# One coordinate of the layer-normed rows is made to carry other numbers, in the first experts and in the second attention

## The chip, the cores and the metric

One Trainium2 chip, all 8 cores, one program on each. The time of a run is device microseconds of the slowest core. Cores 0 to 3 are on one die, 4 to 7 on the other. Every core computes the first attention and the first experts for all 2048 rows, and then the second attention and the second experts for its own 256 rows.

## The reference, cut to what matters

```python
x = L0_attn_x                                   # (1, 2048, 128)
x = layernorm(x + attention0(x))                # 16 heads of 8, a band of +-128 keys
x = layernorm(x + experts0(x))                  # 8 experts, hidden 512, the best 2 of each row
x = layernorm(x + attention1(x))                # 16 heads of 64, causal
x = layernorm(x + experts1(x))                  # 32 experts and a shared one
# layernorm has no scale and no offset: (x - mean) / sqrt(var + 1e-5)
# experts0: out = sum_k weight_k * (gelu(x @ w1[e_k] + b1[e_k]) @ w2[e_k] + b2[e_k])
# attention1: softmax(q k^T / 8 under a causal mask) v, with q, k, v = x wq^T, x wk^T, x wv^T, and then wo
```

The mean of a layer-normed row is zero, so its 128 coordinates sum to zero: coordinate 0 is minus the sum of the other 127. With `w` a weight matrix, `x @ w` is therefore the same as `x[1:] @ (w[1:] - w[0])`, and coordinate 0 is free to carry something else.

## The kernel before, in words

Each core works in stages, and within a stage every engine runs a list of instructions written in order, with semaphore waits between engines. Five engines matter: TensorE (PE), VectorE (DVE), ScalarE (ACT), GpSimd (POOL), and SyncE (SP), which only issues transfers. A product of two float32 matrices that has to be exact enough is made of three products of float32r parts: high by high, high by low, low by high (the function `product`, lines 854 to 858). ScalarE makes the high part by a copy that rounds, VectorE or GpSimd the low part by a subtraction.

**First attention** (`layer0_attention`). The order of all engines is a list of steps, `layer0_steps`: four groups of four heads, g = 0 to 3, and for each group 16 tiles of keys, kb = 0 to 15. The steps of the last group also prepare the first experts' weights. SyncE issues, once the third group's scores are made, the small tables (`Experts0Weights.small`, lines 205 to 209), then `raw1` (2 MB, the eight experts' w1 with the 128 input coordinates on the partitions, line 213) and `raw2` (2 MB, w2, line 214). ScalarE copies expert e's w1 to its high part right behind the exponentials of kb = 7 + e (line 220), and GpSimd subtracts the low part (line 225).

**Between the two** ScalarE and VectorE finish the layer norm of the rows, the rows are stored to DRAM in two halves (`x_rows`, lines 918 and 921), TensorE transposes them (line 964) and makes the router's logits, and VectorE sorts the pairs of row and expert into 39 tiles of 128 rows. Then GpSimd gathers rows by an indirect transfer, up to NG = 6 tiles ahead.

**First experts** (`layer0_experts`, lines 1010 to 1065 for TensorE). For each tile n with its expert e:

- `gathered`: the tile is transposed (line 1008), and split in a high part (ScalarE, line 1108) and a low part (VectorE, line 1240).
- `up`: four products of 128x512: first the bias, as `which` (row e of a table picked by ones) by `b_tab` (line 1017), and then the three of x by w1 (lines 1018 to 1020).
- ScalarE applies gelu (line 1114), TensorE turns the result (line 1027), ScalarE and VectorE split it (lines 1120, 1244).
- `down`: the bias again (line 1034), then w2 by the high and the low part (lines 1038, 1042). VectorE adds the two halves (line 1254), and GpSimd scatters the tile by an indirect transfer (line 954).

**Second attention** (`layer1_attention`). The core's queries of all 16 heads are folded with wq and wk into `qk`, 128 coordinates by 16 tiles of 256 columns; the keys are then the rows themselves, transposed. The order is that of `layer1_steps`. The 16 tiles go in 8 turns of 512 columns, in the order 1, 0, 2, 3, ... 7; turn m takes 2(m + 1) units of one tile of 128 keys, 72 in all. A unit is

- `scores`: the three products of keys by qk (lines 856 to 858, called from line 1607), a fourth that adds minus the row's maximum (`ones_bf` by `shift`, bfloat16, line 1608), and a mask where the tile is the row's own (line 1611);
- ScalarE's exponential into `probs` (line 1674), and GpSimd's sum over the tiles into `total` (lines 1541, 1544);
- `sums`, two units later: the rows by `probs`, one float32 product (line 1621), which the profile lists as two matmuls.

Ahead of a turn `rows` makes its scores once more with high parts only (lines 1584, 1586), VectorE takes their maximum (line 1706), and a `shift` step turns the maxima by a transpose (line 1595) and puts them in place (line 1719). Behind a turn a `denominator` step makes the column sums of `total` by a product with ones (line 1629), VectorE takes the reciprocal (line 1726), and `mix` multiplies (line 1730). The banks and buffers that hold engines together are two banks for `rows`, three for `scores`, two for the sums, and NPB = 5 buffers of `probs`. At u = 30 GpSimd also casts the second experts' owner table (line 1455). Behind the last unit come the head products (lines 1639, 1646) and the layer norm.

**Second experts** follow (`layer1_experts`).

## Time and profile before

| what | value |
|---|---|
| median of 3 runs | 746.95 us (746.69 to 747.16) |
| the profiled execution's own time | 747.48 us |
| span of its slowest core (core 3), first to last instruction | 745.7 us |
| spans of cores 0 to 3 | 744.6, 744.8, 741.7, 745.7 us |
| spans of cores 4 to 7 | 722.5, 719.9, 720.6, 719.2 us |
| busy in core 3's span: PE, DVE, ACT, POOL | 613.7, 425.6, 346.7, 283.4 us |

The profiled execution took 747.48 us, of which the span is 745.7 us; the 1.8 us around it are the start and the end of the program. All rows shown below are of core 3. Times in them are microseconds from the start of the span, unless a mean is marked as ns.

### The profile page before, as it was taken

What the parts mean: (1) busy time and instruction counts of PE and PEld (TensorE: products, weight loads), DVE (VectorE), ACT (ScalarE), POOL (GpSimd) and SP (SyncE); (2) the same over time, 40 slices, a digit from 0 to 9 for tenths busy, and PEclk for the clock granted to TensorE, in tenths of its full rate; (3) what the DMA queues carried; (4) which work ended last, traced back from release to release, by engine and by line L of the source; (5) the groups of instructions that cost most, each with busy time, mean ns of one, the idle gap of its engine ahead of it and who ended that gap; (6) DMA issues with size and microseconds to landing.
All of it is one profiled execution on the core that took longest, in us unless ns stands there. A gap on an engine that the chain in (4) does not pass through costs nothing. (4 is left out here: it accounts for less than half of the span.)

```text
span 745.7 us, 11028 instructions; the slowest of 8 cores (719.2 to 745.7 us)
## 1 busy us (share of the span) xinstructions
PE 613.7 (82%) x3464; PEld 420.7 (56%) x3464; DVE 425.6 (57%) x1270; ACT 346.7 (46%) x755; POOL 283.4 (38%) x326
## 2 busy tenths in 40 slices
PE   4695999989999986518888987546999999999796
PEld 1464656646666643506777876525555555556585
DVE  5069757966889953686333443377576655222323
ACT  2643568657756668653333433256222222233642
POOL 6000222322334349115546554200334565664351
PEclk9868899999999999558989899856899999999898
DMA  4202000200110330511111115318100000000000
GB/s 98 56 4 54 1 1 1 58 1 2 23 36 1 122 131 0 136 40 33 40 34 43 37 40 33 100 35 301 67 1 0 1 0 2 0 1 1 0 1 7
DMA packets 19930, 28.69 MB, mean 38 GB/s; under 512 B 2370, under 2 KB 14148, under 8 KB 19108
## 3 DMA queue, kind: packets, MB, share of 16 engines
q1 hardware_dynamic: 17380, 22.89, 10.8%
q0 software_dynamic: 2496, 5.12, 3.4%
q8 instruction: 30, 0.49, 0.3%
q14 instruction: 24, 0.20, 0.1%
HBM read 20.07 MB, written 3.74 MB: 32 GB/s over the span
## 5 line engine op out<-in xcount | busy, mean ns | idle before, releaser
L651 DVE CUSTOM_DVE_ANT_0 ps<-ps,const 128x384 f32<-128x384 f32 (+1 forms) x256 | 133.5, 563 | 33.3 <-PE ps L492 32.5
L600 ACT ACTIVATE a_probs<-ps 128x384 f32<-128x384 f32 (+1 forms) x256 | 110.4, 484 | 67.2 <-PE ps L510 66.1
L1544 POOL TENSOR_TENSOR a_total<-a_total,a_probs 128x512 f32<-128x512 f32 (+1 forms) x64 | 77.4, 1209 | 60.1 <-ACT a_probs L1674 59.6
L510 PE MATMUL ps<-a_q_st,a_k_own 128*128 128x384 f32 (+1 forms) x256 | 93.9, 388 | 5.1 <-DVE a_row_max L651 5.0
L1674 ACT ACTIVATE a_probs<-ps 128x512 f32<-128x512 f32 x72 | 41.3, 574 | 121.3 <-PE ps L1608 95.4
L492 PE MATMUL ps<-a_k_own,a_q_st 128*128 128x384 f32 (+1 forms) x256 | 88.9, 369 | 9.5 <-DMA a_k_own<-a_k_st 4.8
L431 POOL TENSOR_SCALAR_AFFINE_SELECT a_probs<-a_probs 128x512 f32<-128x512 f32 x60 | 40.1, 668 | 129.6 <-ACT a_probs L600 129.6
L1621 PE MATMUL ps<-a_probs,x 128*128 128x512 f32 (+1 forms) x144 | 70.6, 574 | 0.0
L510 PEld LDWEIGHTS ps<-a_q_st,a_k_own 128*128 128x128 f32 x256 | 47.9, 192 | 38.8 <-ACT a_probs L600 25.8
L1706 DVE TENSOR_REDUCE a_row_max<-ps 128x1 f32<-128x512 f32 (+3 forms) x80 | 47.5, 607 | 37.2 <-PE ps L1584 24.0
L435 POOL TENSOR_SCALAR_AFFINE_SELECT a_probs<-a_probs 128x512 f32<-128x512 f32 x60 | 38.6, 643 | 70.6 <-ACT a_probs L600 70.6
L492 PEld LDWEIGHTS ps<-a_k_own,a_q_st 128*128 128x128 f32 x256 | 49.2, 197 | 23.3 <-ACT a_vT L570 7.5
L1244 DVE TENSOR_TENSOR f_hT_lo<-ps,f_hT_hi 128x512 fp32r<-128x512 f32 x39 | 26.9, 691 | 56.5 <-ACT f_hT_hi L1120 42.3
L954 POOL DMA_INDIRECT z_rows<-f_out,f_target x39 | 38.4, 985 | 54.5 <-DVE f_out L1254 49.2
L526 PE MATMUL ps<-a_probs,a_v_pv 128*32 128x256 f32 (+2 forms) x704 | 53.6, 402 | 6.2 <-POOL a_probs L435 4.0
L1114 ACT ACTIVATE f_hid<-ps 128x512 f32<-128x512 f32 x39 | 23.3, 599 | 73.4 <-PE ps L1020 51.0
L942 POOL DMA_INDIRECT f_x_in<-x_rows,f_source x39 | 39.5, 1013 | 37.0 <-DVE f_owner L1230 26.8
L1584 PE MATMUL ps<-a_x_hi,a_qk_hi 128*128 128x512 f32 (+3 forms) x80 | 44.8, 570 | 7.4 <-DVE a_row_max L1706 5.9
L856 PE MATMUL ps<-a_qk_hi,a_x_hi 128*128 128x512 f32 x72 | 47.0, 653 | 0.8 <-DVE a_shift L1719 0.8
L1726 DVE RECIPROCAL a_rec<-ps 128x512 f32<-128x512 f32 x8 | 26.9, 3357 | 35.9 <-PE ps L1629 35.9
L651 DVE DVE_READ_ACCUMULATOR2_ANT a_row_max<- 128x1 f32 x256 | 35.6, 139 | 0.0
L1038 PE MATMUL ps<-f_w,f_hT_hi 128*128 x156 | 28.9, 309 | 3.5 <-ACT f_hT_hi L1120 3.5
(299 smaller groups left out, 1298.0 us busy)
## 6 DMA issues: line engine op xcount, KB each, us to landing
f_w<-in_ffn SPq DMA_DIRECT2D x2, 3328.0 KB, 19.6
a_k_own<-a_k_st SPq DMA_DIRECT2D x16, 256.0 KB, 4.4
f_raw<-in_w SPq DMA_DIRECT2D x2, 2048.0 KB, 14.3
f_rows<-z_rows SPq DMA_DIRECT2D x8, 256.0 KB, 5.3
x<-in_x SPq DMA_DIRECT2D x4, 256.0 KB, 7.2
x_rows<-x SPq DMA_DIRECT2D x2, 512.0 KB, 4.0
f_x_in<-x_rows,f_source POOLq DMA_INDIRECT x39
z_rows<-f_out,f_target POOLq DMA_INDIRECT x39
```

Source lines behind the costliest of these rows:

```text
L431: nc.gpsimd.affine_select(out=pr[:, :, 0:P], in_=pr[:, :, 0:P], compare_op=ALU.is_gt, fill=0.0, base=0, pattern=[[0, G0], [1, P]], channel ...
L492: nc.tensor.matmul(bank[:, 0:(hi_t - lo + 1) * P], q_st[:, g % QB0, t * P:(t + 1) * P], k_own[:, b, a, lo * P:(hi_t + 1) * P], start=True, ...
L510: nc.tensor.matmul(ps[:, score_bank(u), (lo - kb + 1) * P:(hi_t - kb + 2) * P], k_own[:, b, a, kb * P:(kb + 1) * P], q_st[:, g % QB0, lo * ...
L526: last = nc.tensor.matmul(ps[quadrant(a), OUT_BANK + o % 2, u % TB * P:(v % TB + 1) * P], v_pv[:, b, kb, a, :], probs[:, (g * T + kb) % PB ...
L600: nc.scalar.activation(probs[:, (g * T + kb) % PB0, a, cols], ps[:, score_bank(u), cols], ACT.Exp, scale=SCALE0).then_inc(s_exp, 1)
L651: nc.vector.tensor_tensor_reduce(out=sc, in0=sc, in1=chip.const[:, CONST_MASK + (lo - t + 1) * P:CONST_MASK + (hi_t - t + 2) * P], scale=1 ...
L856: nc.tensor.matmul(out, w_hi, x_hi, start=start, stop=False, **kw)
L1544: nc.gpsimd.tensor_tensor(sums, sums, probs[:, u % NPB, lo:], ALU.add).then_inc(s_total, 1)
L1584: last = nc.tensor.matmul(ps[:, n % ROW_BANKS, 0:width], queries, x_hi[:, keys], start=True, stop=not diag)
L1621: nc.tensor.matmul(ps[:, MIX_BANK + m % 2, lo:], chip.x[:, kt, :], probs[:, n % NPB, lo:], start=kt == 0, stop=n == last_unit(m), skip_gro ...
L1674: nc.scalar.activation(probs[:, u % NPB, lo:], ps[:, SCORE_BANK + u % SCORE_BANKS, lo:], ACT.Exp, scale=SCALE1).then_inc(s_exp, 1)
L1706: nc.vector.reduce_max(row_max[:, t * HALVES1 + half, piece:piece + 1], ps[:, n % ROW_BANKS, 0:width], AX.X).then_inc(s_max, 1)
```

## The change

In the first experts the bias product of `up` goes. The rows are stored and gathered with 1 in coordinate 0, and row 0 of each expert's w1 holds the bias b1. The other 127 rows have w1's row 0 subtracted. For this SyncE loads `raw1` in two halves of four experts, each by three transfers: rows 1 to 127 of w1, the bias into row 0, and w1's row 0 copied to all 128 partitions (`first`, in the place of `raw2`). VectorE makes the subtraction, expert by expert, in the first attention's last group behind the scores of kb = 6 + e, with a column of constants that is 0 in row 0 and -1 below. ScalarE's copy to the high part waits for it, and `raw2` is loaded when all eight are done. The rows are stored in one transfer, when they have been transposed and GpSimd has put the ones in place; GpSimd puts the old coordinate back after the first six gathers. The wait for the bias rows (`which`) moves from `up` to `down`.

In the second attention coordinate 0 of the transposed rows is 1, wk has its coordinate 0 subtracted (VectorE, in the tile loop of the first experts), and minus the maximum is written into row 0 of `qk_hi`; the fourth product of `scores` goes. The maxima are turned by four products of one row each in place of one transpose. In the sums, coordinate 0 of the rows is 1 as well, so that row 0 of the sums is the denominator: GpSimd's `total` goes, VectorE copies row 0 (1x512) and TensorE spreads it to all partitions. wv has its coordinate 0 subtracted (from a transfer that copies it to all partitions). The one float32 product of `sums` becomes three float32r products. For these the rows are split into `rows_hi` and `rows_lo` while qk is made, ScalarE makes each exponential twice (rounded into `p_hi`, and in full into one of NRAW = 2 buffers of `probs`), and GpSimd subtracts them (`p_lo`). The sums follow three units behind in place of two, and a turn's denominator comes right behind the scores of the fourth unit after it. The layer norm's semaphores of the last two stages are shared.

```diff
+        self.first = at("first", [P, N0, F0], self.W1)
...
     def sync(self, sp):
         io = self.chip.io
-        sp.dma_start(self.raw1[:, :, :], io["w1_0"]).then_inc(self.s_raw, 16)
-        sp.dma_start(self.raw2[:, :, :, :], io["w2_0"]).then_inc(self.s_raw2, 16)
+        for half in range(2):
+            of = slice(half * N0 // 2, (half + 1) * N0 // 2)
+            sp.dma_start(self.raw1[1:P, of, :], io["w1_0"][1:P, of, :]).then_inc(self.s_raw[half], 16)
+            sp.dma_start(self.raw1[0:1, of, :], io["bias0"][of, 0:F0].rearrange("(o n) f -> o n f", o=1)).then_inc(self.s_raw[half], 16)
+            sp.dma_start(self.first[:, of, :], io["w1_0"][0:1, of, :].to_broadcast([P, N0 // 2, F0])).then_inc(self.s_raw[half], 16)
+
+    def second(self, sp):
+        sp.wait_ge(self.s_centred, N0)
+        sp.dma_start(self.raw2[:, :, :, :], self.chip.io["w2_0"]).then_inc(self.s_raw2, 16)
+
+    def vector(self, dve, e):
+
+        if e % (N0 // 2) == 0:
+            dve.wait_ge(self.s_raw[e // (N0 // 2)], 48)
+        self.chip.nc.vector.scalar_tensor_tensor(out=self.raw1[:, e, :], in0=self.first[:, e, :], scalar=self.chip.const[:, CONST_NPREV + 1:CONST_NPREV + 2],
+                                                 in1=self.raw1[:, e, :], op0=ALU.mult, op1=ALU.add).then_inc(self.s_centred, 1)
 
     def scalar(self, act, e):
 
-        if e == 0:
-            act.wait_ge(self.s_raw, 16)
+        act.wait_ge(self.s_centred, e + 1)
...
                 experts.sync(sp)
+                experts.second(sp)
...
+                    elif what == "scores" and g == NG0 - 1 and n % G0 == G0 - 1 and n // G0 - EXPERTS_AT + 1 in range(N0):
+                        experts.vector(dve, n // G0 - EXPERTS_AT + 1)
...
-                sp.dma_start(stored[:, 0:EARLY, :], chip.x[:, 0:EARLY, :]).then_inc(s_stored, 16)
-                sp.wait_ge(s_x, T - EARLY - POOLED)
-                sp.wait_ge(s_x_pool, POOLED)
-                sp.dma_start(stored[:, EARLY:T, :], chip.x[:, EARLY:T, :]).then_inc(s_stored, 16)
+                sp.wait_ge(s_first, 2)
+                sp.dma_start(stored, chip.x[:, :, :]).then_inc(s_stored, 16)
...
-                pool.wait_ge(s_stored, 32)
+                pool.wait_ge(s_xT_ps, NC)
+                nc.gpsimd.tensor_copy(x_first[:, :], chip.x[:, :, 0]).then_inc(s_first, 1)
+                pool.wait_ge(s_first, 1)
+                nc.gpsimd.memset(chip.x[:, :, 0:1], 1.0).then_inc(s_first, 1)
+                pool.wait_ge(s_stored, 16)
                 pool.wait_ge(s_found, SOURCE)
                 for n in range(NG):
                     gather(n)
+                nc.gpsimd.tensor_copy(chip.x[:, :, 0], x_first[:, :]).then_inc(s_first, 1)
...
                 def up(n, e):
                     h, b = ps[:, UP_BANK + n % 2, :], n % NXB
-                    pe.wait_ge(s_which, n + 1)
                     pe.wait_ge(s_lo_x, n + 1)
                     if n >= 2:
                         pe.wait_ge(s_hid, n - 1)
                     hi, lo = (w[:, bass.ds(e, 1), :].rearrange("p a f -> p (a f)") for w in (w1_hi, w1_lo))
-                    nc.tensor.matmul(h, which[:, n % NOB, :], b_tab[:, 0:F0], start=True, stop=False)
-                    nc.tensor.matmul(h, xT_hi[:, b, :], hi, start=False, stop=False)
+                    nc.tensor.matmul(h, xT_hi[:, b, :], hi, start=True, stop=False)
                     nc.tensor.matmul(h, xT_hi[:, b, :], lo, start=False, stop=False)
...
-                    nc.tensor.matmul(o[:, 0:E], which[:, n % NOB, :], b_tab[:, F0:F0 + E], start=True, stop=False, skip_group_check=True)
+                    pe.wait_ge(s_which, n + 1)
+                    nc.tensor.matmul(o[:, 0:E], which[:, n % NOB, :], b_tab[:, :], start=True, stop=False, skip_group_check=True)
...
+                    if n in WK_AT:
+                        weights.vector(dve, WK_AT.index(n))
+                dve.wait_ge(s_first, 3)
...
-        dividing = turn > 0 and kt == min(DENOMINATOR_AT, ORDER1[turn] * CHUNK_TILES + 1)
+        dividing = u == last_unit(divided) + SUMS_BEHIND1 + 1
         if dividing:
-            steps.append(("denominator", turn - 1))
+            steps.append(("denominator", divided))
+            divided += 1
...
-SUMS_BEHIND1 = 2
+SUMS_BEHIND1 = 3
...
+        pairs = slice(part * PAIRS1 // 4, (part + 1) * PAIRS1 // 4)
+        nc.vector.tensor_tensor(self.wk[:, pairs, :], self.wk[:, pairs, :],
+                                self.wk_first[:, pairs].unsqueeze(2).to_broadcast([P, PAIRS1 // 4, E]), ALU.subtract).then_inc(self.s_wk, 1)
...
-        NPB = 5
+        NPB, NLOW, NRAW = 5, 4, 2
...
+                sp.wait_ge(s_own, 2)
+                sp.dma_start(wv_first, io["wv1"][0:1, :].to_broadcast([P, H1 * D1])).then_inc(s_first, 16)
                 later.sync(sp)
...
-                    sums = total[:, m % 2, lo:]
-                    if kt == 0:
-                        if m >= 2:
-                            pool.wait_ge(s_den, m - 1)
-                        nc.gpsimd.tensor_copy(sums, probs[:, u % NPB, lo:]).then_inc(s_total, 1)
-                    else:
-                        pool.wait_ge(s_total, u)
-                        nc.gpsimd.tensor_tensor(sums, sums, probs[:, u % NPB, lo:], ALU.add).then_inc(s_total, 1)
+                    if u >= NLOW:
+                        pool.wait_ge(s_pv, u + 1 - NLOW)
+                    nc.gpsimd.tensor_tensor(p_lo[:, u % NLOW, lo:], probs[:, u % NRAW, lo:], p_hi[:, u % NPB, lo:].bitcast(F32), ALU.subtract).then_inc(s_p_lo, 1)
...
-                        nc.tensor.transpose(ps[0:BLOCKS1, DEN_BANK, 0:P // 2].bitcast(BF16), neg_max[:, n % SHIFTS1, :], ident_bf[:, :]).then_inc(s_negT, 1)
+                        for b in range(BLOCKS1):
+                            last = nc.tensor.matmul(ps[0:1, DEN_BANK, b * P:(b + 1) * P], neg_max[:, n % SHIFTS1, b:b + 1], ident_bf[:, :], start=True, stop=True)
+                        last.then_inc(s_negT, 1)
...
-                        product(nc, to[:, lo:], x_hi[:, tile(kt)], x_lo[:, tile(kt)], hi, low, stop=False)
-                        last = nc.tensor.matmul(to[:, lo:], ones_bf[:, :], shift[:, m % SHIFTS1, :, :].rearrange("p b q -> p (b q)")[:, lo:],
-                                                start=False, stop=not masked)
+                        last = product(nc, to[:, lo:], x_hi[:, tile(kt)], x_lo[:, tile(kt)], hi, low, stop=not masked)
...
-                        nc.tensor.matmul(ps[:, MIX_BANK + m % 2, lo:], chip.x[:, kt, :], probs[:, n % NPB, lo:], start=kt == 0,
-                                         stop=n == last_unit(m), skip_group_check=True).then_inc(s_pv, 1)
+                        if kt % TB == 0:
+                            pe.wait_ge(s_rlo, kt // TB + 1)
+                        to, slot = ps[:, MIX_BANK + m % 2, lo:], n % NPB
+                        nc.tensor.matmul(to, rows_hi[:, kt, :], p_hi[:, slot, lo:], start=kt == 0, stop=False, skip_group_check=True)
+                        nc.tensor.matmul(to, rows_lo[:, kt, :], p_hi[:, slot, lo:], start=False, stop=False, skip_group_check=True)
+                        pe.wait_ge(s_p_lo, n + 1)
+                        nc.tensor.matmul(to, rows_hi[:, kt, :], p_lo[:, n % NLOW, lo:], start=False, stop=n == last_unit(m), skip_group_check=True).then_inc(s_pv, 1)
...
-                        pe.wait_ge(s_total, last_unit(n) + 1)
+                        pe.wait_ge(s_den_sb, n + 1)
                         pe.wait_ge(s_shift, shifted_before(n))
                         if n:
                             pe.wait_ge(s_rec, n)
-                        nc.tensor.matmul(ps[:, DEN_BANK, :], ones, total[:, n % 2, :], start=True, stop=True).then_inc(s_den, 1)
+                        nc.tensor.matmul(ps[:, DEN_BANK, :], ones[0:1, :], den[:, n % 2, :], start=True, stop=True).then_inc(s_den, 1)
...
+                    if n < NC:
+                        if n == 0:
+                            act.wait_ge(s_ones, 1)
+                        nc.scalar.activation(rows_hi[:, n * TB:(n + 1) * TB, :], chip.x[:, n * TB:(n + 1) * TB, :], ACT.Copy).then_inc(s_rhi, 1)
...
-                        act.wait_ge(s_total, u + 1 - NPB)
-                    nc.scalar.activation(probs[:, u % NPB, lo:], ps[:, SCORE_BANK + u % SCORE_BANKS, lo:], ACT.Exp, scale=SCALE1).then_inc(s_exp, 1)
+                    if u >= NRAW:
+                        act.wait_ge(s_p_lo, u + 1 - NRAW)
+                    nc.scalar.activation(p_hi[:, u % NPB, lo:], ps[:, SCORE_BANK + u % SCORE_BANKS, lo:], ACT.Exp, scale=SCALE1)
+                    nc.scalar.activation(probs[:, u % NRAW, lo:], ps[:, SCORE_BANK + u % SCORE_BANKS, lo:], ACT.Exp, scale=SCALE1).then_inc(s_exp, 1)
...
+                    if n % 2:
+                        tiles = slice(n // 2 * TB, (n // 2 + 1) * TB)
+                        dve.wait_ge(s_rhi, n // 2 + 1)
+                        nc.vector.tensor_tensor(rows_lo[:, tiles, :], chip.x[:, tiles, :], rows_hi[:, tiles, :].bitcast(F32), ALU.subtract).then_inc(s_rlo, 1)
...
-                        if n >= SHIFTS1:
-                            dve.wait_ge(s_st, last_unit(n - SHIFTS1) + 1)
-                        negT = ps[0:BLOCKS1, DEN_BANK, 0:P // 2].bitcast(BF16)
-                        wide = [BLOCKS1, BLOCKS1, P]
-                        nc.vector.tensor_tensor(shift[0:BLOCKS1, n % SHIFTS1, :, :], negT.unsqueeze(1).to_broadcast(wide),
-                                                chip.const[0:BLOCKS1, CONST_IDENT:CONST_IDENT + BLOCKS1].unsqueeze(2).to_broadcast(wide),
-                                                ALU.mult).then_inc(s_shift, 1)
+                        cols = slice(ORDER1[n] * BANK, (ORDER1[n] + 1) * BANK)
+                        nc.vector.tensor_copy(flat(qk_hi[:, :, :, :])[0:1, cols], ps[0:1, DEN_BANK, :]).then_inc(s_shift, 1)
+                        if n == 1:
+                            dve.wait_ge(s_first, 16)
+                            nc.vector.tensor_tensor(wv[:, :], wv[:, :], wv_first, ALU.subtract).then_inc(s_wv, 1)
+                    elif what == "sums" and n == last_unit(UNITS1[n][0]):
+                        m = UNITS1[n][0]
+                        dve.wait_ge(s_pv, n + 1)
+                        dve.wait_ge(s_wv, 1)
+                        if m >= 2:
+                            dve.wait_ge(s_den, m - 1)
+                        nc.vector.tensor_copy(den[:, m % 2, :], ps[0:1, MIX_BANK + m % 2, :]).then_inc(s_den_sb, 1)
```

## Rows read from the trace of the kernel before

**Rows 1.** Busy time by stage: stretch, length, five engines, PEclk, DMA share, GB/s.

```profile
270.00:304.00 34.00, 22.54 (x188) 12.57 (x185) 13.31 (x52) 26.36 (x62) 22.94 (x30) 0.96 0.00 0
338.50:474.20 135.70, 115.89 (x701) 100.83 (x701) 60.81 (x168) 50.92 (x116) 72.14 (x73) 0.91 0.19 37
522.00:560.00 38.00, 34.81 (x142) 20.65 (x143) 25.30 (x39) 7.74 (x15) 13.43 (x14) 0.94 0.09 34
560.00:657.00 97.00, 94.26 (x347) 52.82 (x346) 48.83 (x63) 26.00 (x45) 54.52 (x48) 1.00 0.00 1
657.00:682.00 25.00, 25.00 (x87) 13.51 (x86) 4.05 (x2) 7.55 (x13) 17.34 (x14) 1.00 0.00 0
```

**Rows 2.** Timeline of SyncE, the issue of the load of w1.

```profile
252.20 0.43 SPq L213 DMA_DIRECT2D f_raw<-in_w  x1
```

**Rows 3.** Busy time in 4 us stretches while w1 and w2 load, columns of rows 1.

```profile
256.00:260.00 4.00, 4.00 (x26) 3.03 (x25) 2.98 (x11) 1.95 (x5) 1.22 (x2) 1.00 0.98 336
260.00:264.00 4.00, 3.62 (x23) 1.96 (x21) 3.93 (x18) 2.35 (x7) 1.23 (x3) 1.00 0.99 299
264.00:268.00 4.00, 3.47 (x33) 1.91 (x33) 2.95 (x11) 2.62 (x8) 1.53 (x3) 1.00 0.92 371
```

**Rows 4.** Timeline of ScalarE, copies of w1 (experts 0, 4) and of w2.

```profile
273.44 0.64 ACT L220 ACTIVATE f_w_hi<-f_raw 128x512 fp32r<-128x512 f32 x1
...
284.77 0.64 ACT L220 ACTIVATE f_w_hi<-f_raw 128x512 fp32r<-128x512 f32 x1
...
312.82 4.25 ACT L1072 ACTIVATE f_w<-f_raw 128x512 fp32r<-128x512 f32 x8
```

**Rows 5.** Groups by line, 330 to 340 us, VectorE: xcount, busy us, mean ns.

```profile
L1259 DVE SCALAR_TENSOR_TENSOR f_b_tab<-f_b_hi,const,f_bias 128x640 fp32r<-128x640 f32 x1 | 0.9, 879 | 0.0
```

**Rows 6.** Timeline of TensorE, the first experts: one tile's start to the next tile's.

```profile
350.14 0.47 PE L1017 MATMUL ps<-f_b_tab,f_which 128*128 128x512 f32 x1
...
350.45 0.39 PE L1018 MATMUL ps<-f_w_hi,f_xT_hi 128*128 x1
...
350.68 0.40 PE L1019 MATMUL ps<-f_w_lo,f_xT_hi 128*128 x1
...
352.68 0.45 PE L1017 MATMUL ps<-f_b_tab,f_which 128*128 128x512 f32 x1
```

**Rows 7.** Groups by line, 338.5 to 474.2 us, TensorE and GpSimd.

```profile
L1017 PE MATMUL ps<-f_b_tab,f_which 128*128 128x512 f32 x39 | 20.0, 513 | 8.7 <-issue 4.2 <-DVE f_which L1236 2.3 <-ACT f_hid L1114 2.1
...
L954 POOL DMA_INDIRECT z_rows<-f_out,f_target x38 | 37.5, 986 | 54.2 <-DVE f_out L1254 49.2 <-issue 5.0
L942 POOL DMA_INDIRECT f_x_in<-x_rows,f_source x35 | 34.9, 996 | 9.4 <-issue 9.4
```

**Rows 8.** Timeline of TensorE, the second attention: one unit of the last turn.

```profile
673.39 0.79 PE L856 MATMUL ps<-a_qk_hi,a_x_hi 128*128 128x512 f32 x1
...
674.26 0.40 PE L858 MATMUL ps<-a_qk_hi,a_x_lo 128*128 128x512 f32 x1
674.50 0.39 PE L1608 MATMUL ps<-a_shift,a_ones_bf 128*128 128x512 bf16 x1
674.72 1.02 PE L1621 MATMUL ps<-a_probs,x 128*128 128x512 f32 x2
675.18 0.79 PE L856 MATMUL ps<-a_qk_hi,a_x_hi 128*128 128x512 f32 x1
```

**Rows 9.** Groups by line, 657 to 679 us, GpSimd and ScalarE.

```profile
L1544 POOL TENSOR_TENSOR a_total<-a_total,a_probs 128x512 f32<-128x512 f32 x12 | 15.4, 1284 | 6.5 <-ACT a_probs L1674 6.3
...
L1674 ACT ACTIVATE a_probs<-ps 128x512 f32<-128x512 f32 x12 | 7.2, 597 | 15.2 <-PE ps L1608 13.9 <-PE ps L1611 1.3
```

**Rows 10.** Groups by line and form, 522 to 560 us, VectorE.

```profile
L1706 DVE TENSOR_REDUCE a_row_max<-ps 128x1 f32<-128x512 f32 x16 | 10.9, 682 | 4.8 <-PE ps L1584 4.7
L1726 DVE RECIPROCAL a_rec<-ps 128x512 f32<-128x512 f32 x2 | 6.7, 3356 | 2.1 <-PE ps L1629 2.1
```

**Rows 11.** Timeline of GpSimd, the second experts' owner table.

```profile
598.87 3.10 POOL L1455 CAST f_owner<-f_w 128x1664 fp32r<-128x1664 f32 x2
```

More of the change, by code:

```diff
@@ L1478, in layer1_attention @@
         neg_max = sb("a1_neg_max", [P, SHIFTS1, BLOCKS1], BF16)
-        shift = sb("a1_shift", [P, SHIFTS1, BLOCKS1, P], BF16)
-        probs = sb("a1_probs", [P, NPB, BANK])
-        total = sb("a1_total", [P, 2, BANK])
+        probs = sb("a1_probs", [P, NRAW, BANK])
+        p_hi, p_lo = sb("a1_p_hi", [P, NPB, BANK], F32R), sb("a1_p_lo", [P, NLOW, BANK], F32R)
+        spare = chip.y[:, 3 * TQ:3 * TQ + 2 * TB, :]
+        spread, wv_first, den = spare[:, 0:T // TB, :], spare.rearrange("p t e -> p (t e)"), spare[0:1, :, :].rearrange("p (b t) e -> p b (t e)", b=2)
         rec = sb("a1_rec", [P, 2, BANK])
@@ L1895, in layer1_experts @@
         with nc.Block() as block:
-            own_norm(chip, block, "f1", False)
+            own_norm(chip, block, own, 1)
         with nc.Block() as block:
```

117 lines of the change are left out of this document (71 added, 46 removed).

## The prediction

> **What bounds the kernel now.** I first read the busy time by stage, to see which engine fills each stage that the change touches [rows 1]. The second attention is TensorE's: it is busy for 34.8 of 38 us, then 94.3 of 97, then all of 25, at a granted clock of 0.94 to 1.00 (2.4 GHz). VectorE has 25.3 of those first 38 us, so it has little room there and ample room later. The first experts are TensorE's only in part: 115.9 of 135.7 us. Their 39 tiles take 3.48 us each on average, yet an undisturbed tile runs from 350.14 to 352.68, 2.54 us [rows 6]. The other 37 us are interruptions, in which ScalarE or VectorE comes late. In the end of the first attention (270 to 304 us) no engine is full, and DMA is idle. Then I read the timelines for the price of one matmul, and last the loads of the first experts' weights, since the change alters their shape and puts a wait on them in VectorE's queue.
>
> **The first experts' bias.** Each tile loses one 128x512 product. Such products start 0.23 us apart (350.45 and 350.68) [rows 6], and 39 x 0.23 = 9.0 us. Waiting before that product cost another 2.3 us for `which` [rows 7], which `down` now wants much later. Against it: GpSimd issues two indirect transfers a tile, of 986 and 996 ns, with 9.4 us of issue time over 35, or 0.27 each. That is 2 x 1.26 = 2.52 us a tile, as long as TensorE's 2.54. Gathers run six tiles ahead and GpSimd catches up during interruptions, so I let it take 1 us, and count none of the 2.3, since part of it is VectorE being late anyway. **Minus 8 us**; bounds minus 1 (GpSimd paces every tile) and minus 11.
>
> **The centring of w1.** Eight VectorE instructions of 128x512: the same form took 879 ns at 640 columns [rows 5], so 0.70 each, 5.6 us in a stretch where VectorE is busy for 13.3 of 34 us [rows 1]. They cost nothing if their data are there. The data are the question. The load of w1 is issued at 252.20 [rows 2], and ScalarE wants expert 0 at 273.44 and expert 4 at 284.77 [rows 4]. Before, the 4 MB of w1 and w2 passed together. Now each half is 127 rows of 8 KB (1.04 MB), one row of bias, and 1.05 MB of copies of row 0 on 128 partitions. The bytes before expert 4 can start are as many as before. But 127 is a prime: sixteen engines, or eight, four or two, cannot have equal shares of 127 rows. The trace has no load with such a count, so I bound it. With even shares, at 299 to 371 GB/s [rows 3], the 4.2 MB of both halves take 11 to 14 us and land by 267, before 273.44, and the cost is nothing. With all 127 rows on one engine the rate is a sixteenth per engine at its busy share: 371/(16 x 0.92) = 25.2 GB/s, 336/(16 x 0.98) = 21.4, 299/(16 x 0.99) = 18.9 [rows 3].
>
> I take one engine, because equal shares of 127 rows leave no other count, and 25.2 GB/s, because that row is nearest to a memory which the other fifteen engines leave alone. A half then needs 1.04 MB/25.2 = 41.3 us, and 2.6 us for that engine's sixteenth of the copies: 43.9 us. The first half lands at 296 us, 23 us too late for expert 0. The second lands at 252.2 + 87.8 = 340.0; with 0.7 us of centring ScalarE copies expert 4 at 340.7, not 284.77: **plus 56 us**. The first wait lies inside this. At 21.4 GB/s it is 71, at 18.9 it is 85.
>
> This wait stands in VectorE's queue. Behind it are the last group's outputs, and with them the banks that TensorE transposes into; ScalarE's exponentials stand behind its own copy of w1, and GpSimd's masks behind those. So all engines stop, nothing else is in flight, and the rest of the stage follows unshortened. TensorE restarts twice at the lower clock (PEclk 0.50, or 1.2 GHz, is seen wherever it idled long): plus 2, bounds 0 and 4.
>
> The Trainium skill has a rule on this: DMA: Bandwidth & Descriptors, section "Why a DMA increments its semaphore by 16 and not by 1". A transfer uses the largest number of engines up to 16 that divides the outermost count on both sides, and it names 127 partitions as a case of one engine. By this rule the sum is the one above; without it, the load is free and the sum is the first rival's.
>
> `raw2` is now issued when all eight are centred. Experts 0 to 4 took 2.8 us each (273.44 to 284.77), so expert 7 comes 8.5 us behind expert 4, and 2 MB need 6 to 7 us at the rates of [rows 3]. ScalarE wants w2 28 us behind expert 4 (312.82 against 284.77) [rows 4], so some 12 us of cover are left; without it the load would cost its 7. The later store of the rows is covered by the router's sort, for which GpSimd's first gather waits in any case; without that cover it would cost some 4 us, 1 MB at those rates. Four centrings of wk (128x256, under 0.5 us each) lie in VectorE's 75 idle us of the tile loop [rows 1].
>
> **The second attention.** In the last turn a unit takes 675.18 - 673.39 = 1.79 us [rows 8]. Float32r and bfloat16 products start 0.24 us apart (674.26, 674.50, 674.72). Four of them are 0.94, so the float32 product of the sums costs 0.85. After: six float32r products, 6 x 0.235 = 1.41. That saves 0.38 us for 64 wide units and half for 8 narrow ones: 25.8 us. What comes off:
>
> - The others keep up narrowly. ScalarE makes two exponentials of 0.60 us a unit, and GpSimd one subtraction, 1.28 us by the form of `total` [rows 9], against TensorE's 1.41. Two units' loop, with NRAW = 2, is 1.2 + 1.28 and two handovers, some 2.7 us, or 1.35 a unit. No loss, but no room.
> - From 522 to 560 us, 20 units: TensorE would need 38 - 7 = 31 us, while VectorE has 25.3, plus 1.4 for wv and 2.0 for the copies of row 0. With queues in order, half of the gain goes: 3.5 us.
> - The reciprocal (3356 ns) [rows 10] holds the row maxima, and TensorE's two banks; with shorter units it covers less. Four turns of 0.75: 3 us.
> - Denominator: a copy of some 0.7 us now stands between sums and product, 8 x 0.2 = 1.5. Three more products a `shift`: 1.5.
> - At the start VectorE subtracts rows_lo, 128x512, 0.7 us a piece by [rows 5], two of four ahead of what TensorE awaits: 1.4. The owner cast holds GpSimd for 3.10 us [rows 11], and now the sums wait for GpSimd, with some 1.5 us in hand: 1.5.
> - At the end a second exponential, a subtraction and the copy follow each other ahead of the last denominator: 1.6.
>
> Together 14.0, so **minus 12 us**; bounds minus 3 (GpSimd and ScalarE pace at 1.6 us a unit) and minus 22 (only start and end are paid).
>
> **The sum.** 747.5 (the profiled execution) + 56 + 2 - 8 - 12 = 785.5; that execution is 0.5 above the median of 746.95, so 785.
>
> **Rivals.** *The load is spread after all.* Then 747 - 20 = 727, faster. It decides at the rate at which both halves land by 284 us: 2.19 MB in 32 us, 68 GB/s, which is three engines; up to a wait of 20 us the change still pays. For it: nothing in the trace forbids uneven shares. Against it: 127 has no equal ones. Chance 0.14. *One engine, and the second attention is paced by GpSimd or ScalarE:* 785 + 9 = 794. For it: 1.35 against 1.41 leaves no room for a late semaphore. Against it: 0.06 us a unit are left even so, and sums three units behind give slack. Chance 0.20. *The stall and the gains nearly cancel* (two engines at 25 GB/s, or a load that partly overlaps): near 747, 0.02. The forecast itself has 0.64.
>
> **Range.** One engine at 25.2 to 21.4 GB/s and gains between 31 and 4 put the time between 767 and 817; these hold nearly all of the 0.84 of the two one-engine cases. About 0.2% is what a measurement here can tell from no change. Faster 0.14, same 0.02, slower 0.84.
>
> **What would show it.** Right: from about 273 to 296 and again to 340 us all four engines stand idle, with VectorE waiting on the w1 load and a DMA share near 1/16 (0.06) at 25 GB/s. The first experts' undisturbed tile takes 2.3 us, and the last turn's unit 1.41. Wrong: w1 landed by 270 us, or a unit of 1.6 us or more with TensorE waiting for `p_lo`.

## The result and the profile of the changed kernel

The changed kernel takes 790.95 us (790.28 to 794.26, 4 runs), beside 747.06 for the kernel before: a ratio of 1.0595, 95% interval 1.0565 to 1.0626. It is slower by 44 us; 785 was predicted. The profiled execution took 791.04 us (span 789.3), that of before 747.48. In some executions the chip is some per cent slower whatever the kernel: medians here are over all runs, ratios compare fast runs only, and so can differ a little from the ratio of the medians.

I read the chain of stages first. Below are four marks on TensorE's timeline of core 3 in the kernel before (start us, duration us, then the instruction): the router's first transpose, the first product behind the first experts' tiles, the second attention's first score, and the product that follows its last sum.

```profile
303.90 1.94 PE L964 MATMUL ps<-const,x 128*128 128x128 f32 x8 [5.07 <-PEq L392]
...
474.19 2.82 PE L1422 MATMUL ps<-a_wk,a_wq 64*128 64x128 f32 x32 [0.52 <-DVE f_out L1254]
...
521.76 0.79 PE L856 MATMUL ps<-a_qk_hi,a_x_hi 128*128 128x512 f32 x1 [0.77 <-DVE a_shift L1719]
...
682.96 1.97 PE L1639 MATMUL ps<-a_mixed,a_wv 128*64 128x128 f32 x32
```

The same marks in the changed kernel:

```profile
360.87 1.94 PE L993 MATMUL ps<-const,x 128*128 128x128 f32 x8 [5.08 <-PEq L414]
...
527.89 2.82 PE L1470 MATMUL ps<-a_wk,a_wq 64*128 64x128 f32 x32 [0.52 <-DVE f_out L1287]
...
577.08 0.80 PE L881 MATMUL ps<-a_qk_hi,a_x_hi 128*128 128x512 f32 x1 [0.77 <-DVE a_qk_hi L1779]
...
724.82 3.43 PE L1692 MATMUL ps<-a_mixed,a_wv 128*64 128x128 f32 x32
```

| up to | before | after | difference | of it in this stage |
|---|---|---|---|---|
| router's start | 303.90 | 360.87 | +57.0 | +57.0 |
| end of the tiles | 474.19 | 527.89 | +53.7 | -3.3 |
| first score | 521.76 | 577.08 | +55.3 | +1.6 |
| heads | 682.96 | 724.82 | +41.9 | -13.5 |
| end of the span | 745.7 | 789.3 | +43.6 | +1.7 |

Almost everything that is lost is lost ahead of the router. Busy time of each engine there, in two stretches of core 3 (length, five engines, PEclk, DMA share, GB/s):

```profile
278.00:296.00 18.00, 0.05 (x1) 0.00 (x0) 0.00 (x0) 0.00 (x0) 0.00 (x0) 0.59 0.06 27
320.00:340.00 20.00, 0.00 (x0) 0.00 (x0) 0.00 (x0) 0.00 (x0) 0.00 (x0) 0.50 0.06 26
```

The engines stand still, and the DMA share is 0.06, a sixteenth, at 26 to 27 GB/s. Who ends it is on VectorE's timeline, before the first and the fifth centring of w1:

```profile
298.67 1.42 DVE L236 SCALAR_TENSOR_TENSOR f_raw<-f_first,const,f_raw 128x512 f32<-128x512 f32 x2 [27.74 <-DMA f_first<-in_w]
...
341.44 1.41 DVE L236 SCALAR_TENSOR_TENSOR f_raw<-f_first,const,f_raw 128x512 f32<-128x512 f32 x2 [35.43 <-DMA f_first<-in_w]
```

The releaser is named `f_first`, but three transfers share one semaphore. Most of `f_first` moves in two short stretches (389 GB/s from 274 to 276, 295 from 316 to 318); which of the three brings its last part at 298.7 and 341.4 the profile does not show. The halves land at 298.7 and 341.4; 296 and 340.0 were predicted.

The two gains, on TensorE's timeline: a tile of the first experts behind an interruption (core 3), and two units of the last turn.

```profile
410.02 0.45 PE L1045 MATMUL ps<-f_w_hi,f_xT_hi 128*128 x1
...
411.90 0.56 PE L1070 MATMUL ps<-f_w,f_hT_lo 128*128 x4
412.30 0.45 PE L1045 MATMUL ps<-f_w_hi,f_xT_hi 128*128 x1
```

```profile
709.96 0.40 PE L881 MATMUL ps<-a_qk_hi,a_x_hi 128*128 128x512 f32 x1
...
711.36 0.40 PE L881 MATMUL ps<-a_qk_hi,a_x_hi 128*128 128x512 f32 x1
```

The tile takes 2.28 us, where it took 2.54 [rows 6], and the unit 1.40, where it took 1.79 [rows 8]. The unit's gain arrives in the stage (-13.5); the tile's does not (-3.3, where 39 x 0.23 = 9.0). The reason is seen on a core of the other die, core 5, where the tiles are rarely interrupted:

```profile
449.94 0.50 PE L1045 MATMUL ps<-f_w_hi,f_xT_hi 128*128 x1 [0.17 <-issue]
...
451.87 0.56 PE L1070 MATMUL ps<-f_w,f_hT_lo 128*128 x4
452.57 0.49 PE L1045 MATMUL ps<-f_w_hi,f_xT_hi 128*128 x1
```

Here a tile takes 2.63 us. The product at 452.57 starts 0.70 us behind the group of four listed before it, where the same step takes 0.40 behind an interruption (411.90 to 412.30 above), and no releaser is named. The kernel before, with one product more, takes 2.51 to 2.65 in most tiles of this core, and 2.51 behind an interruption too. So 2.28 is what a tile takes only while TensorE catches up; undisturbed it is no shorter than before.

### The profile page after: what moved, and what is told of

The parts are those of the page before. It is cut to its first block and busy times, and to the rows that moved or that the text cites. A ratio compares the mean times of both kernels' runs of the same rounds, so it can differ in the third digit from the quotient of the medians.

```text
span 789.3 us, 11162 instructions; the slowest of 8 cores (768.9 to 789.3 us)
## 1 busy us (share of the span) xinstructions
PE 600.7 (76%) x3449; PEld 433.7 (55%) x3449; DVE 439.8 (56%) x1296; ACT 381.8 (48%) x831; POOL 288.0 (36%) x328
## 5 line engine op out<-in xcount | busy, mean ns | idle before, releaser
L533 PE MATMUL ps<-a_q_st,a_k_own 128*128 128x384 f32 (+1 forms) x256 | 96.3, 398 | 60.3 <-ACT a_probs L623 55.4
L1591 POOL TENSOR_TENSOR a_p_lo<-a_probs,a_p_hi 128x512 fp32r<-128x512 f32 x72 | 88.6, 1235 | 73.1 <-ACT a_probs L1733 71.7
L533 PEld LDWEIGHTS ps<-a_q_st,a_k_own 128*128 128x128 f32 x256 | 49.5, 199 | 95.2 <-issue 66.5
L1732 ACT ACTIVATE a_p_hi<-ps 128x512 fp32r<-128x512 f32 x72 | 41.4, 575 | 75.4 <-PE ps L883 51.3
L1769 DVE TENSOR_REDUCE a_row_max<-ps 128x1 f32<-128x512 f32 (+3 forms) x80 | 48.0, 607 | 28.5 <-PE ps L1631 17.2
L549 PE MATMUL ps<-a_probs,a_v_pv 128*32 128x256 f32 (+2 forms) x704 | 56.0, 418 | 2.5 <-ACT a_probs L623 1.4
L966 POOL DMA_INDIRECT f_x_in<-x_rows,f_source x39 | 37.9, 972 | 31.6 <-DVE f_owner L1263 21.5
L236 DVE SCALAR_TENSOR_TENSOR f_raw<-f_first,const,f_raw 128x512 f32<-128x512 f32 x8 | 8.1, 1058 | 63.2 <-DMA f_first<-in_w 63.2
L1631 PE MATMUL ps<-a_x_hi,a_qk_hi 128*128 128x512 f32 (+3 forms) x80 | 32.8, 420 | 7.8 <-DVE a_row_max L1769 5.1
L1066 PE MATMUL ps<-f_w,f_hT_hi 128*128 x156 | 30.9, 324 | 6.9 <-ACT f_hT_hi L1153 6.8
L242 ACT ACTIVATE f_w_hi<-f_raw 128x512 fp32r<-128x512 f32 x8 | 5.1, 642 | 58.0 <-DVE f_raw L236 58.0
```

The lines of the kernel that those rows point to most:

```text
L533: nc.tensor.matmul(ps[:, score_bank(u), (lo - kb + 1) * P:(hi_t - kb + 2) * P], k_own[:, b, a, kb * P:(kb + 1) * P], q_st[:, g % QB0, lo * ...
L549: last = nc.tensor.matmul(ps[quadrant(a), OUT_BANK + o % 2, u % TB * P:(v % TB + 1) * P], v_pv[:, b, kb, a, :], probs[:, (g * T + kb) % PB ...
L1591: nc.gpsimd.tensor_tensor(p_lo[:, u % NLOW, lo:], probs[:, u % NRAW, lo:], p_hi[:, u % NPB, lo:].bitcast(F32), ALU.subtract).then_inc(s_p_ ...
L1732: nc.scalar.activation(p_hi[:, u % NPB, lo:], ps[:, SCORE_BANK + u % SCORE_BANKS, lo:], ACT.Exp, scale=SCALE1)
L1769: nc.vector.reduce_max(row_max[:, t * HALVES1 + half, piece:piece + 1], ps[:, n % ROW_BANKS, 0:width], AX.X).then_inc(s_max, 1)
```

## Experiments

All twelve ran on chips on which the kernel before took 747.8 to 748.1 us (medians) and on which cores 4 to 7 are the longer ones (in the profiles above it is cores 0 to 3). Totals are therefore compared with the kernel before and with each other, and stages by the mean over four cores of a die.

**1. The load alone, put right and put in.** The first is the changed kernel with even shares, the second the kernel before with the uneven load alone.

```diff
-            sp.dma_start(self.raw1[1:P, of, :], io["w1_0"][1:P, of, :]).then_inc(self.s_raw[half], 16)
+            sp.dma_start(self.raw1[16:P, of, :], io["w1_0"][16:P, of, :]).then_inc(self.s_raw[half], 16)
+            sp.dma_start(self.raw1[1:16, of, :], io["w1_0"][1:16, of, :]).then_inc(self.s_raw[half], 16)
...
```

> The changed kernel with each 127-row load of w1 made as two, of 112 rows (16 x 7) and of 15 rows; nothing else differs. Theory (the 57 us before the router are the time in which one DMA engine brings 127 rows): both halves of w1 land by 270 us, the router's first transpose is back at 304 us (303.9 before, 360.9 in the changed kernel), and the time is 791 - 57 = 734. Rival (the wait comes from what was put around the load, that is the copies of row 0, the issue behind them, or the centring in VectorE's queue): the stall stays in whole or in large part, over 760.

```diff
-        sp.dma_start(self.raw1[:, :, :], io["w1_0"]).then_inc(self.s_raw, 16)
+        for half in range(2):
+            of = slice(half * N0 // 2, (half + 1) * N0 // 2)
+            sp.dma_start(self.raw1[1:P, of, :], io["w1_0"][1:P, of, :]).then_inc(self.s_raw, 16)
+            sp.dma_start(self.raw1[0:1, of, :], io["w1_0"][0:1, of, :]).then_inc(self.s_raw, 16)
...
```

> The kernel before, with one thing of the change: w1 is loaded in two halves, each as rows 1 to 127 and row 0 by itself; no copies of row 0, no centring, and ScalarE waits for all of it ahead of expert 0. Theory: 2.08 MB at 26 GB/s on one DMA engine take 80 us from 252, so that expert 0 is copied at some 333 to 338 us instead of 273.4; the time is 747 + 60 to 65 = 807 to 812, and the DMA share in the wait is 0.06. Rival (several engines share 127 rows when nothing else is queued): 747 to 760.

With even shares: 738.56 us, ratio to the kernel before 0.9863 (0.9813 to 0.9913). That is 52 us less than the changed kernel took, by cutting each 127-row transfer in two. With the uneven load alone the kernel before takes 813.16 us. ScalarE's first copy of w1 there, on core 6:

```profile
337.69 0.63 ACT L223 ACTIVATE f_w_hi<-f_raw 128x512 fp32r<-128x512 f32 x1 [62.51 <-DMA f_raw<-in_w]
```

333 to 338 was expected for it, and 807 to 812 for the time, so the time came out a little longer. The first rival of each run falls: in e1_even_rows the copies of row 0 and the centring stay and the wait goes, and here neither is there and the wait stays.

**2. Is it the prime, the odd count, or equal shares?** The changed kernel with 122 and 5 rows instead of 127.

```diff
-            sp.dma_start(self.raw1[1:P, of, :], io["w1_0"][1:P, of, :]).then_inc(self.s_raw[half], 16)
+            sp.dma_start(self.raw1[1:123, of, :], io["w1_0"][1:123, of, :]).then_inc(self.s_raw[half], 16)
+            sp.dma_start(self.raw1[123:P, of, :], io["w1_0"][123:P, of, :]).then_inc(self.s_raw[half], 16)
...
```

> The changed kernel with each 127-row load of w1 made as two, of 122 rows (2 x 61) and of 5 rows. Theory (equal shares: the largest number of engines up to 16 that divides the rows; 122 gives 2): 1.0 MB over two engines of 26 GB/s is 19 us a half, the halves land at about 272 and 292 us instead of 298 and 341, with a DMA share of 0.12 meanwhile, and the time is 738.6 + 8 to 10 = 747 to 749. Rival (only a prime, or an odd count, is slow; or the shares are uneven but many): 738 to 740. Rival (a start at row 1 is what keeps it on one engine): 790.

It takes 752.59 us, ratio 1.0070 (1.0034 to 1.0107); 747 to 749 was expected. A stretch in which only the 122-row transfers run (core 5), and below it the same place in e1_even_rows (core 5, where copies of row 0 move as well), columns as above:

```profile
264.00:268.00 4.00, 3.61 (x33) 1.93 (x34) 2.94 (x10) 2.62 (x9) 1.67 (x3) 1.00 0.13 53
```

```profile
258.00:262.00 4.00, 3.84 (x25) 2.35 (x23) 3.93 (x17) 2.27 (x6) 1.64 (x3) 1.00 1.05 317
```

122 = 2 x 61 rows: two sixteenths, 53 GB/s, twice the rate of 127 rows. With 112 = 16 x 7 the share is full. Equal shares explain all three; a transfer that starts at row 1 is common to those of 127 and 122 rows, but their rates differ by a factor of two, so the start alone does not decide. The stall was longer than expected: the mean start of the router was 320.9 us, against 307.2 in e12_even_again, 13.6 later where 8 to 10 was expected. VectorE waited for the halves until 280.3 and 303.0 us, where 272 and 292 was expected:

```profile
280.28 1.42 DVE L237 SCALAR_TENSOR_TENSOR f_raw<-f_first,const,f_raw 128x512 f32<-128x512 f32 x2 [10.22 <-DMA f_first<-in_w]
...
303.02 1.41 DVE L237 SCALAR_TENSOR_TENSOR f_raw<-f_first,const,f_raw 128x512 f32<-128x512 f32 x2 [15.40 <-DMA f_first<-in_w]
```

SyncE's timeline has a part of what was left out:

```profile
254.89 20.20 SPq L225 DMA_DIRECT2D f_raw<-in_w  x1
275.14 1.20 SPq L226 DMA_DIRECT2D f_raw<-in_bias  x1
```

The issue at 254.89 is that of the second half's five rows, the sixth of the eight transfers. It was held for 20.2 us, so the last two, the second half's bias and its copy of row 0, left late. Why the first half came 8 us late, whose transfers had all been issued by then, is not shown.

**3. What each part is worth.** The first has the even loads and the first experts' part alone; the second the second attention's part alone, with w1 and the bias as before.

From e1_even_rows to the first (`rows_before` to `layer1_experts` are also put back as they were before):

```diff
-                    if n in WK_AT:
-                        weights.vector(dve, WK_AT.index(n))
```

> The loads of e1_even_rows and the first experts' part of the change alone; the second attention is as in the kernel before (no centring of wk, no constant row in xT). The experts' stage of the changed kernel was 2.7 us shorter (132.95 against 135.68), where minus 8 was predicted. Theory (that small gain is the stage's own): 747 - 3 = 744, and e1_even_rows lies some 11 below this. Rival (the 57 us stall or wk's centring moved the stage's interruptions and hid the gain): 739 to 740.

From the kernel before to the second (the rest of its diff is that of the change from `rows_before` on):

```diff
+                    if n in WK_AT:
+                        weights.vector(dve, WK_AT.index(n))
```

> The kernel before with the second attention's part of the change alone (centring of wk, constant row in xT, float32r sums, denominator from the sums); w1, its load and the first experts' bias product are as before. In e1_even_rows and e3_experts_only the first experts' part was worth nothing or cost a little (749.7 against 747.9 for the kernel before), and the second attention took 147 to 151 us against 160 to 163. Theory (the whole gain is the second attention's, 12 to 13 us from its first score to the heads, less 1 to 2 ahead of it and 1 to 2 behind it): 736 to 738, at or below e1_even_rows (738.6). Rival (the first experts' part is worth the 8 us predicted, and e3's reading was the chip's): 743 to 745.

The first experts' part alone takes 749.70 us, ratio 1.0018 (0.9990 to 1.0047): no gain, even with the load put right. The attention's part alone takes 737.93, ratio 0.9873 (0.9828 to 0.9917), as good as both together. The theory of e3_experts_only (744) and its rival (739 to 740) both fall; that of e5_attention_only holds.

**4. Why the experts' part is worth nothing.** Two losses were open: the eight centrings counted at nothing, and the tile that doesn't get shorter. e12_even_again, which is e1_even_rows once more, is the measure.

```diff
-        self.chip.nc.vector.scalar_tensor_tensor(out=self.raw1[:, e, :], in0=self.first[:, e, :], scalar=self.chip.const[:, CONST_NPREV + 1:CONST_NPREV + 2],
-                                                 in1=self.raw1[:, e, :], op0=ALU.mult, op1=ALU.add).then_inc(self.s_centred, 1)
...
-        act.wait_ge(self.s_centred, e + 1)
+        if e % (N0 // 2) == 0:
+            act.wait_ge(self.s_raw[e // (N0 // 2)], 64)
```

> e1_even_rows without the eight centrings of w1 in VectorE's queue (ScalarE copies w1 as it lands; the term that centring takes out is left out, so the experts' hidden rows are other ones). The loads, the copies of row 0 among them, stay. The prediction counted these eight at nothing; in e1_even_rows the router starts at 305.0 to 308.1 us, in the kernel before on the same sort of chip at 302.2 to 307.3, and a centring takes 737 to 1771 ns, mean about 1.1 us, where 0.70 was counted. Theory (VectorE's queue is not slack there, and what stands in it moves the end of the first attention): the router starts 2 to 3 us earlier, and the time falls by as much. Rival (the later start is the spread between chips and cores): no difference of more than 1 us in the mean over the cores.

> e1_even_rows once more, as the measure for the runs on this chip: 736 to 740, router's start at 305 to 308 us.

e12_even_again took 738.50 us and e9_no_centring 737.53, a difference that the spread of their runs covers; so the total does not show it. The stage tells more: the router starts at 303.2 us in the mean of the eight cores without the centrings, and at 307.2 with them, 4.0 us. Other kernels bear it out, with a smaller size: the six other runs with even loads and centrings have 306.1 to 307.4, and e8_before_again and e5_attention_only (below), which have neither, 304.5 and 303.2. So the centrings cost 2 to 4 us here. The loads in halves and the copies of row 0 are in e9_no_centring too, and cost nothing beside that. The centrings' own row, core 5 of e12_even_again (ns min/median/max, first and last start):

```profile
L237 DVE SCALAR_TENSOR_TENSOR f_raw<-f_first,const,f_raw x8: 737/1116/1771, 271.5 to 294.8; 128x512 f32<-128x512 f32 x8
```

A median of 1.12 us, where 0.70 had been counted, in a queue that had been taken for slack.

For the tile I took away, one at a time, whatever could pace it:

```diff
+                    if n + 1 < TILES0:
+                        expert[n + 1] = pe.value_load(owner[0:1, n + 1:n + 2], min_val=0, max_val=N0 - 1)
                     if n >= 2:
                         down(n - 2, expert[n - 2])
```

> e1_even_rows with TensorE's load of the expert's number made one tile ahead, before the products of down(n - 2), instead of right before up(n). In the changed kernel TensorE stands 0.56 us ahead of up's first product in 20 of 39 tiles with no releaser shown (8.6 us; 4.2 before). Theory (the removed bias product had hidden the register load and the address arithmetic, which are now bare): these 8.6 us nearly go, and the time is 4 to 8 us below e1_even_rows. Rival (GpSimd's two indirect transfers of 1.26 us a tile, or the late ScalarE, pace the stage): the 0.56 us go and come back as another wait, and the time is within 1 us of e1_even_rows.

```diff
-                    nc.tensor.matmul(h, xT_hi[:, b, :], lo, start=False, stop=False)
```

This kernel leaves out the low part of w1.

> e1_even_rows without the product of w1_lo and xT_hi (a term of the split product is left out, so the result is less exact): 39 more products of 0.23 us off TensorE. Theory (TensorE's products no longer pace the tiles): the stage on the quiet die stays at 115 to 117 us. Rival (they do): it falls by 9 us to 106 to 108.

```diff
+                for n in range(TILES0):
...
+                    sp.dma_start(x_in[:, n % NG, :], x_rows[n % T * P:(n % T + 1) * P, :]).then_inc(s_in[n % NG], 16)
...
-                for n in range(NG):
-                    gather(n)
...
-                    if n + NG < TILES0:
-                        gather(n + NG)
```

> e1_even_rows with the 39 indirect gathers taken off GpSimd: SyncE issues plain loads of fixed rows in their place (so the experts see other rows, and their results are not the reference's). GpSimd keeps the 39 indirect scatters. On the die with few interruptions a tile of e1_even_rows takes 2.63 to 2.76 us, and 2.27 only behind a stall; before it was 2.51 to 2.66 with one product more. Theory (GpSimd, 2 x 1.26 = 2.52 us a tile and what it waits for, is what paces the tiles): they fall to some 2.3, and the stage from first transpose to wqk on that die from 115 to 117 us to some 103 to 106. Rival (another chain or TensorE's own sequencer paces them): they stay at 2.6 to 2.76, the stage within 2 us.

```diff
                 def up(n, e):
                     h, b = ps[:, UP_BANK + n % 2, :], n % NXB
+                    pe.wait_ge(s_which, n + 1)
...
-                    pe.wait_ge(s_which, n + 1)
...
                     if n < TILES0:
                         expert[n] = pe.value_load(owner[0:1, n:n + 1], min_val=0, max_val=N0 - 1)
-                        up(n, expert[n])
                     if 1 <= n <= TILES0:
                         turn(n - 1)
+                    if n < TILES0:
+                        up(n, expert[n])
```

> e1_even_rows with the transposes of the tile before (turn(n - 1)) put between TensorE's load of the expert's number and up's products, and the wait for the mark back ahead of up's first product, where the kernel before has it. A quiet tile takes 2.63 to 2.80 us here and 2.51 to 2.66 before, though up has one product less; with GpSimd's gathers gone it stayed at 2.63 to 2.80, with another product gone it was 2.49 to 2.66. Theory (the load, the address arithmetic and the waits stand bare ahead of up's first product, since the bias product no longer runs there): with four transposes of 0.44 us there instead, a quiet tile falls towards 2.3 to 2.4, and the quiet die's stage by 8 to 12 us. Rival (TensorE's sequencer needs so long for a tile in whatever order, as the exchange of one place for another in e4_register_ahead suggests): 2.6 to 2.8.

> The kernel before, unchanged, for a profile on the same chip as these runs. If the chips are alike: the router starts at 302 to 306 us and the quiet die's first experts take 113 to 115 us. If e1_even_rows's later start of the router (305 to 308) is the chip's, this run shows it too; if it is the centring's, it does not.

Stage of the tiles, from the first gathered transpose to the product behind the last tile, mean of four cores of the profiled execution (the quiet tile, one that no interruption disturbs, is read on core 0 or 1):

| kernel | cores 0 to 3 | cores 4 to 7 | quiet tile | time |
|---|---|---|---|---|
| e8_before_again | 113.2 | 135.5 | 2.51 to 2.66 | 748.81 (one run) |
| e3_experts_only | 116.1 | 131.8 | | 749.70 |
| e5_attention_only | 113.5 | 135.4 | | 737.93 |
| e12_even_again | 115.2 | 131.0 | 2.63 to 2.80 | 738.50 |
| e4_register_ahead | 115.3 | 131.2 | 2.63 to 2.80 | 740.03 |
| e10_register_covered | 115.8 | 134.4 | 2.46 to 2.68 | 736.07 (one run) |
| e7_one_product_less | 111.3 | 129.7 | 2.49 to 2.66 | 740.67 (two runs) |
| e6_gathers_by_sync | 110.1 | 110.3 | 2.63 to 2.80 | 713.29 (one run) |

The table has noise of its own: e1_even_rows, which is the same kernel as e12_even_again, has 116.3 and 131.7.

What follows, row by row. Without the bias product the quiet cores' stage is 2 to 3 us longer and the other cores' some 4 us shorter. Neither is 9. Loading the expert's number a tile earlier changes nothing in the sum: TensorE's idle time ahead of `up`'s first product with no releaser named falls from 6.9 to 0.6 us over the stage (core 0), and the tile stays as long, since the steps between the products of `down` get longer instead. One more product less takes some 0.1 us off a tile and 4 us off the quiet stage, not 0.23 and 9. Moving the transposes ahead of `up`, and the wait for the mark back into it, gives much the same tile (2.46 to 2.68), but the first three tiles together then take 1.9 us more (core 0), and the stage is no shorter; the two moves were not told apart. And without GpSimd's gathers the quiet tile is what it was: GpSimd does not pace the quiet cores. Their stage is 5 us shorter all the same, since the few interruptions that they have go too.

Put together, this says why the experts' part is worth nothing: on cores 4 to 7, which end last, the router starts at 307.5 us in e3_experts_only and at 303.4 in e8_before_again, 4.1 later, and the tiles take 131.8 instead of 135.5, 3.7 less. One cancels the other.

In e6_gathers_by_sync the difference between the dies is gone. The medians of both dies' spans, with gathers by GpSimd (e12_even_again) and by SyncE (e6_gathers_by_sync):

```profile
die 0 (median of its cores): 715.8 us, clock 0.903
die 1 (median of its cores): 731.2 us, clock 0.894
```

```profile
die 0 (median of its cores): 707.2 us, clock 0.908
die 1 (median of its cores): 708.9 us, clock 0.899
```

The end of the kernel is set by the die whose tiles are interrupted, and the interruptions (some 20 us a stage) go with GpSimd's indirect gathers. These, far more than TensorE's products, set the length of the stage that I predicted a gain for.

## Why the prediction held, and where it did not

**The load of w1 (+56 and +2; measured +57 to the router).** Held, by its own steps. One engine at 25.2 GB/s was predicted and 26 measured; the halves came 2.7 and 1.4 us later than worked out; all engines stood idle from 278 to 296 and from 316 to 340, with a DMA share of 0.06 for most of it. TensorE's granted clock was 0.50, the lower level, at the end of the second wait. The rule that the prediction cited (Trainium skill, DMA: Bandwidth & Descriptors, section "Why a DMA increments its semaphore by 16 and not by 1") was right here: by it 127 rows go to one engine and 122 to two, and the runs show 26 and 53 GB/s. The rival in which the load is spread after all falls. The +2 for the restart did not show: ScalarE's copy of expert 4 came at 342.22 instead of 284.77, 57.5 us late, and the router 57.0 (core 3), so nothing was added behind the wait.

**The centring of w1 (0; 2 to 4 once the load is even).** This step failed. The prediction said that eight instructions of 0.70 us cost nothing in a stretch where VectorE is busy 13.3 of 34 us [rows 1]. A mean over 34 us was no evidence: they stand in a queue whose next item others wait for, and their median was 1.12 us, not 0.70 [rows 5]. In the changed kernel, where several of them ran just behind a standstill, it was 0.75 (0.72 to 1.77), and the wait covered what they cost. What makes them longer elsewhere was not tested. So the 785 did not suffer from it, but the rival of 727 was too low for this reason and the next.

**The first experts' bias (-8; measured -3.3 on core 3).** This is the term that was mis-sized, and a wrong step lay under it. The undisturbed tile was forecast at 2.3 us, by taking 0.23 from 2.54. It is 2.28 only behind an interruption; the quiet cores have 2.63 to 2.80. I had read 2.54 as the sum of TensorE's products, and took it that nothing else would pace a shorter tile. The bound of -1, GpSimd pacing every tile, came nearer to the number but not to the cause: the quiet cores aren't GpSimd's either. (Its 2.52 us a tile also counted the gathers' 0.27 us of issue for the scatters, which have 5.0 us over 38, or 0.13 [rows 7]; that makes 2.38.) What paces the quiet tile was not settled. Products count for a part of it (some 0.1 of 0.23), and so does what stands ahead of `up`'s first product. For the cores that end last, most of what keeps a tile above that is the interruptions that come with the gathers. I had seen those 37 us, and treated them as fixed time around a TensorE-bound loop, without asking whether the removed work lay in them.

**The second attention (-12; measured -11.8).** Held: from the tiles' end to the heads the two traces differ by +1.6 - 13.5. The unit of 1.41 is 1.40. That the seven deductions add up to the right 14 is in part luck, since they were not measured one by one. From the first unit to the twenty-first 0.5 us is gained, over the other 51 units 14.2 (the third product of these three units' scores starts at 522.78, 574.00 and 679.50 before, and at 578.10, 628.81 and 720.13 after), and 1.2 is given back behind the last score, where 1.6 was counted. For the copies of the denominator 1.5 us was counted in all. One of them alone held TensorE for 2.2 us, and behind that wait its granted clock was 0.53 from 602 to 606 us, near the lower level:

```profile
601.98 1.85 PE L1681 MATMUL ps<-y,const 1*128 1x512 f32 x2 [2.20 <-DVE y L1789]
```

The rival in which GpSimd or ScalarE paces the units falls: from 690 to 720 us, in the last turn, TensorE waits for nobody.

**Behind it (nothing; measured +1.7).** The copy ahead of the last denominator was counted; what it does to the stage behind was not. TensorE stands 0.77 us for it, and the products behind it start at the lower clock (columns as before):

```profile
724.00:728.00 4.00, 4.00 (x34) 3.09 (x33) 3.07 (x1) 0.60 (x1) 0.00 (x0) 0.64 0.02 4
```

The 32 products of the first heads took 3.43 us, 1.97 before: 1.5 of the 1.7.

The sum: predicted +58 - 8 - 12 = +38, measured +57.0 - 3.3 - 11.8 + 1.7 = +43.6. The 5.6 us between are the bias term (4.7), the stage behind (1.7) and 0.2 of the second attention, less 1.0 on the load. The range of 767 to 817 does not quite come out of its own terms: 747.5 + 56 + 0 - 31 is 772.5, and 747.5 + 71 + 4 - 4 is 818.5; the measured 790.95 lies well inside either.

## What to carry to other kernels

Before cutting a row off a transfer, factor the count that is left: 127 rows cost 57 us here, 112 and 15 nothing measurable. When a product is taken out, first find a stretch where its engine is the bound on the cores that end last; here the stage that paid in full was the one in which TensorE was busy 94.3 of 97 us. And where two changes come together, time them apart: the attention's part alone, 737.93 us, is as fast as both, and leaves w1 as it was.

## What the runs showed of the hardware that was not expected

An issue on SyncE can be held while a transfer ahead of it runs on one or two engines. In the changed kernel (SyncE's timeline, core 3) the issue of the small bias row took 17.7 and 39.6 us, where the others of these loads took 0.4 to 1.8; so the second half of w1 was issued at 272, and the second copy of row 0 only at 313:

```profile
252.91 0.38 SPq L224 DMA_DIRECT2D f_raw<-in_w  x1
253.33 17.71 SPq L225 DMA_DIRECT2D f_raw<-in_bias  x1
271.09 0.84 SPq L226 DMA_DIRECT2D f_first<-in_w  x1
271.98 1.53 SPq L224 DMA_DIRECT2D f_raw<-in_w  x1
273.55 39.62 SPq L225 DMA_DIRECT2D f_raw<-in_bias  x1
313.21 1.77 SPq L226 DMA_DIRECT2D f_first<-in_w  x1
```

It did not decide the time here, as the slow transfer never stopped: the halves still came 42.8 us apart. Anything else queued on SyncE would have waited. In e2_only_127 the row by itself was held in the same way, 17.2 and 37.8 us, and in e12_even_again and e1_even_rows no issue of these loads took over 0.81 (core 3). Why an issue is held, and why it is let go while the slow transfer still moves, is not shown.

The four cores of one die took 22 us more for the same 39 tiles than the other four (135.5 against 113.2 in e8_before_again), at nearly the same clock, and that went entirely with GpSimd's indirect gathers (110.3 against 110.1). Which die it is differs from chip to chip. Whether it is the gathers' issue, their reads or where their rows lie was not told apart.
